# Attention tiles of four heads and four batches, paired scores, the scan behind the first shift, and norms folded into the weights

### What is the reference?

```python
scores = jnp.einsum('bhqd,bhkd->bhqk', q, k) / math.sqrt(dk)      # q and k from the same projection
sc = jax.nn.softmax(jnp.where(damb, scores, NEG), axis=-1)
sc = sc * smb * damb
distcum = jnp.cumsum(sc, axis=-1)
disttot = jnp.sum(sc, axis=-1, keepdims=True)
dist = jnp.sqrt(jnp.clip((disttot - distcum) * pos, 0.0, None))
te = jnp.clip(jnp.exp(dist * gamma), 1e-05, 100000.0)
scores = jnp.where(smb, scores * te, NEG)
scores = jax.nn.softmax(jnp.where(damb, scores, NEG), axis=-1)
out = jnp.einsum('bhqk,bhkd->bhqd', scores, v)
...
x = layernorm(query + concat @ oW.T + ob, ln1_g, ln1_b)
x = layernorm(x + relu(x @ w1.T + b1) @ w2.T + b2, ln2_g, ln2_b)  # layers 0 and 2
```

### What does the change do?

- A tile is now four heads of four batches: heads 0 to 3 sit on the first 64 of the contraction rows and heads 4 to 7 on the last 64. Tiles t and t+1 (t even) get their scores together, in every second round, from the two row halves into the two banks psS0 and psS1; each matmul contracts 64 rows and streams 256 columns. The same holds for the masks (twins is an identity stacked in both halves).
- Scores of a pair wait for the raw copies of both tiles before. The causal matmul stands ahead of the scores in TensorE's round, and ScalarE's raw copy moves from the round after into the tile's own round, behind the first exponential.
- VectorE's scan moves from the head of the round to behind the first shift and the first reciprocal.
- Gains and biases of all norms but the last are folded once, at the start, into kWT, vWT, w1T, centre_g and the bias columns; what the affine operation wrote is now written by the scale itself.
- kx is half as large, vx and the weighted values are laid out for the new tiles, and the weighted matmuls alternate between the two column halves.

```diff
-        kx = [sb(f"kx{n}", [P, H, TOK]) for n in range(L)]
+        kx = [sb(f"kx{n}", [P, HP, TOK]) for n in range(L)]
...
-                                sp.dma_start(kx[layer][rows, h, :], kh[rows, layer, :]).then_inc(kx_filled[layer], 16)
+                                sp.dma_start(kx[layer][rows, h % HP, :], kh[rows, layer, :]).then_inc(kx_filled[layer], 16)
...
+                return ap.unsqueeze(1).to_broadcast([S, BT, HP * S])
+
+            def halves(x):
...
             def scores(i, layer, c, t):
 
-                n = tile_no(i, layer, c, t)
-                after(pe, raw_done, n + 1 - 2)
+                if t % 2:
+                    return
+                n = tile_no(i, layer, c, t)
+                after(pe, raw_done, n)
                 if t == 0:
                     pe.wait_ge(done["key"], job_count(i, "key", layer, c))
                     pe.wait_ge(kx_filled[layer], line(i, 16 * H, 16 * H * (c + 1)))
                     if first(i, c):
                         pe.wait_ge(mask_ready, BT * (layer + 1))
-                nc.tensor.matmul(psS[t % 2][:], identb[:], mask_bias[:, layer], start=True, stop=False, skip_group_check=True)
-                for b in range(BT):
-                    tok = slice((t * BT + b) * S, (t * BT + b + 1) * S)
-                    last = nc.tensor.matmul(psS[t % 2][b * S:(b + 1) * S, :], kh[:, layer, tok], kx[layer][:, :, tok],
-                                            start=False, stop=True, skip_group_check=True)
-                last.then_inc(scores_ready, 1)
+                for x in range(2):
+                    half, own = halves(x)
+                    nc.tensor.matmul(psS[x][:], twins[half], over_batches(mask_bias[half, layer, own]),
+                                     start=True, stop=False, skip_group_check=True)
+                for j in range(BT):
+                    for b in range(BT):
+                        first_token = (t * BT + j * BT + b) * S
+                        tok = slice(first_token, first_token + S)
+                        for x in range(2):
+                            half, _ = halves(x)
+                            last = nc.tensor.matmul(psS[x][b * S:(b + 1) * S, j * HP * S:(j + 1) * HP * S], kh[half, layer, tok],
+                                                    kx[layer][half, :, tok], start=False, stop=True, skip_group_check=True)
+                            if (j, b) == (BT - 1, BT - 1):
+                                last.then_inc(scores_ready, 1)
 
             def causal(i, layer, c, t):
 
                 n = tile_no(i, layer, c, t)
+                x = t % 2
+                half, own = halves(x)
                 pe.wait_ge(shift1_done, n + 1)
-                nc.tensor.matmul(psS[t % 2][:], identb[:], causal_bias[:, BMASK[layer]], start=False, stop=True,
+                nc.tensor.matmul(psS[x][:], twins[half], causal_bias[half, BMASK[layer]], start=False, stop=True,
                                  skip_group_check=True).then_inc(causal_ready, 1)
 
...
-                for b in range(BT):
-                    for g in range(HP):
+                for g in range(HP):
+                    for b in range(BT):
                         last = nc.tensor.matmul(psO[b * S:(b + 1) * S, g * VW:(g + 1) * VW],
-                                                PT[t % 2][:, g, b * S:(b + 1) * S], vx[layer][:, t * BT + b, g, :],
+                                                PT[t % 2][:, g, b * S:(b + 1) * S], vx[layer][:, (t // 2) * HP + (g // 2) * BT + b, (t % 2) * 2 + g % 2, :],
                                                 start=True, stop=True)
                 last.then_inc(weighted_ready, 1)
...
-                        pe.wait_ge(affine_done, norm_no(i, 1, c, 1) + 1)
+                        pe.wait_ge(scaled, norm_no(i, 1, c, 1) + 1)
...
-                    nc.tensor.matmul(dst[:], centre[:], x1T[:] if layer == 2 else xT[:, layer], start=True, stop=False)
+                    nc.tensor.matmul(dst[:], centre_g[:, 1] if layer == 2 else centre[:], x1T[:] if layer == 2 else xT[:, layer],
+                                     start=True, stop=False)
...
                                             start=False, stop=(kind == "ff2"))
@@ -508,8 +540,8 @@
                 jobs(i, PARTS * r)
                 stage(i, r, 3, logitsT)
                 jobs(i, PARTS * r + 1)
+                stage(i, r, 0, causal)
                 stage(i, r, -1, scores)
-                stage(i, r, 0, causal)
                 jobs(i, PARTS * r + 2)
                 stage(i, r, 3, weighted)
 
...
+            nc.scalar.mul(cols[:, HKB, :], psT[:, 0:L], 0.5).then_inc(wT_done, 1)
+            for dst, src in ((cols[:, VB, :], psT[:, L:2 * L]), (cols[:, OB, :], psT[:, OB * L:OB * L + L]),
+                             (cols[:, BF2, :], psT[:, BF2 * L:BF2 * L + L]), (b1c[:, 0, :], psT[:, 8 * L:8 * L + FC]),
+                             (b1c[:, 2, :], psT[:, 8 * L + FC:8 * L + 2 * FC])):
+                nc.scalar.copy(dst, src).then_inc(wT_done, 1)
+            for dst, src, n, l in ((kWT[:, 2], kWT[:, 2], G1, 1), (vWT[:, 2], vWT[:, 2], G2, 0), (w1T[:, 0], w1T[:, 0], G1, 0),
+                                   (w1T[:, 1], w1T[:, 1], G1, 2), (centre_g[:, 0], centre[:], G1, 0),
+                                   (centre_g[:, 1], centre[:], G1, 1), (centre_g[:, 2], centre[:], G1, 2)):
+                nc.scalar.activation(dst, src, ACT.Copy, scale=cols[:, n, l:l + 1]).then_inc(wT_done, 1)
             act.wait_ge(wT_done, WT_DONE)
...
             def step(i, r):
                 stage(i, r, 2, roots)
-                stage(i, r, 1, keep_raw)
                 jobs(i, PARTS * r)
                 stage(i, r, 2, decays)
                 norms(i, PARTS * r)
@@ -663,6 +700,7 @@
                 norms(i, PARTS * r + 1)
                 stage(i, r, 3, probs)
                 stage(i, r, 0, exp1)
+                stage(i, r, 0, keep_raw)
                 jobs(i, PARTS * r + 2)
                 stage(i, r, 1, logs)
                 norms(i, PARTS * r + 2)
...
-                nc.vector.tensor_tensor(att[:, layer, t].rearrange("p (g e d) -> p g e d", g=HP, e=2),
-                                        att_parts[:, :, 0:2 * DK].rearrange("p g (e d) -> p g e d", e=2),
-                                        rden2[:, t].unsqueeze(3).to_broadcast([P, HP, 2, DK]), ALU.mult).then_inc(att_done, 1)
+                first_pair, own = t // 2 * 2, slice(t % 2 * D // 2, (t % 2 + 1) * D // 2)
+                nc.vector.tensor_tensor(att[:, layer, first_pair:first_pair + BT, own].rearrange("p j (h d) -> p j h d", h=HP),
+                                        per_j(att_parts[:, :, 0:DK]), per_j(rden2[:, t].unsqueeze(2).to_broadcast([P, H, DK])),
+                                        ALU.mult).then_inc(att_done, 1)
...
                 dve.wait_ge(rstd_done, n + 1)
-                after(dve, affine_done, n)
-                nc.vector.scalar_tensor_tensor(normed[:], centred[:], cols[:, bias, layer:layer + 1], rstd[:],
-                                               ALU.add, ALU.mult).then_inc(scaled, 1)
...
-            def affine(i, place, layer, c, which):
-
-                dve.wait_ge(scaled, norm_no(i, layer, c, which) + 1)
-                gain, bias = (G1, B1) if which == 1 else (G2, B2)
...
-                    dst = outT
-                    after(dve, stored, line(i, 16, 16 * c))
-                nc.vector.tensor_scalar(dst[:], normed[:], cols[:, gain, layer:layer + 1], cols[:, bias, layer:layer + 1],
+                    dst = normed
+                    after(dve, affine_done, line(i, 1, c))
+                nc.vector.scalar_tensor_tensor(dst[:], centred[:], cols[:, bias, layer:layer + 1], rstd[:],
+                                               ALU.add, ALU.mult).then_inc(scaled, 1)
...
+            def affine(i, place, layer, c, which):
+
+                if (layer, which) != (2, 2):
+                    return
+                dve.wait_ge(scaled, norm_no(i, layer, c, which) + 1)
+                after(dve, stored, line(i, 16, 16 * c))
+                nc.vector.tensor_scalar(outT[:], normed[:], cols[:, G2, 2:3], cols[:, B2, 2:3],
                                         ALU.mult, ALU.add).then_inc(affine_done, 1)
...
             def step(i, r):
 
-                stage(i, r, 1, scan)
                 stage(i, r, 0, max1)
                 stage(i, r, 1, den1_of)
                 stage(i, r, 0, shift1)
                 stage(i, r, 1, rden1_of)
+                stage(i, r, 1, scan)
                 norms(i, PARTS * r, 2, scale)
                 stage(i, r, 4, rden2_of)
...
                 n = tile_no(i, layer, c, t)
                 pool.wait_ge(scan_done, n + 1)
-                nc.gpsimd.tensor_tensor(W[t][:], W[t][:], decay[:, layer], ALU.mult).then_inc(decay_done, 1)
+                own = decay[:, layer, t % 2 * HP * S:(t % 2 + 1) * HP * S].unsqueeze(1).to_broadcast([P, BT, HP * S])
+                w = W[t][:].rearrange("p (j k) -> p j k", j=BT)
```

(82 more changed lines are left out.)

### What does the profiler show before the change?

How to read it: one execution, slowest core, us unless ns; L and a number is a source line. 1 busy time by engine, 2 the same in 40 slices (tenths; PEclk the granted TensorE clock), 3 DMA queues, 4 the chain that set the end, 5 groups by cost and what they waited for, 6 DMA issues and landing times.

```text
span 1278.5 us, 23638 instructions
## 1 busy us (share of the span) xinstructions
PE 1141.2 (89%) x6618; PEld 556.4 (44%) x6618; DVE 1140.3 (89%) x2105; ACT 1002.8 (78%) x1835; POOL 902.8 (71%) x993
## 2 busy tenths in 40 slices
PE   3777899999999999999999999999999999999866
PEld 2343444444444444444444444444444444444423
DVE  5867999999999999999999999999999999989661
ACT  1657888788888888888888889788887888888652
POOL 4847877777677777767776876867787776777360
PEclk9779999999999999999999999999999999999977
DMA  5000000000100000100010010001000001000000
GB/s 127 9 17 18 26 18 26 22 11 25 25 25 16 27 22 8 29 21 25 16 32 17 9 32 16 25 21 29 16 25 19 14 25 25 26 18 17 5 13 9
DMA packets 25112, 28.89 MB, mean 23 GB/s; under 512 B 10564, under 2 KB 12532, under 8 KB 25076
## 3 DMA queue, kind: packets, MB, share of 16 engines
q1 hardware_dynamic: 20424, 26.89, 7.8%
q10 hardware_dynamic: 4652, 1.57, 0.7%
HBM read 10.87 MB, written 4.98 MB: 12 GB/s over the span
## 4 chain that ended last, share of the span: by engine, by line
PE 38%; DVE 23%; issue 14%; ACT 10%; POOL 8%; DMA 4%; SPq 1%; DVEq 0%; POOLq 0%; ACTq 0%
PE psJ L483 8%; POOL tree L907 7%; PE psJ L492 7%; PE psS L414 5%; PE psO L440 4%; DVE W L736 4%; DVE neg L757 4%; DVE W L753 3%; DMA xT<-in_x 3%; PE psT L381 3%; DVE normed L786 2%; PE psJ L490 2%; DVE E L728 2%; ACT vx L607 2%; DVE neg L721 2%
## 5 line engine op out<-in xcount | busy, mean ns | idle before, releaser
L915 POOL TENSOR_TENSOR W<-W,decay 128x512 f32<-128x512 f32 x192 | 244.2, 1272 | 100.8 <-DVE W L736 100.8
L907 POOL TENSOR_TENSOR tree<-tree 128x128 f32<-128x128 f32 (+1 forms) x384 | 285.9, 744 | 30.1
L736 DVE TENSOR_TENSOR_SCAN W<-E,keep 128x512 f32<-128x512 f32 x192 | 283.3, 1475 | 5.2 <-ACT E L558 5.2
L907 POOL TENSOR_TENSOR tree<-E 128x256 f32<-128x256 f32 x192 | 168.6, 878 | 153.4 <-ACT E L558 152.9
L922 POOL TENSOR_TENSOR W<-W,rden 128x512 f32<-128x512 f32 x192 | 200.4, 1044 | 43.3 <-DVE rden L746 39.0
L414 PE MATMUL psS<-kx,kh 128*64 128x512 f32 x768 | 211.2, 629 | 0.0
L440 PEld LDWEIGHTS psO<-vx,PT 128*64 128x64 f32 x3072 | 157.9, 140 | 112.6 <-issue 104.9
L440 PE MATMUL psO<-vx,PT 128*64 128x34 f32 x3072 | 179.6, 229 | 4.8 <-ACT PT L587 2.4
L558 ACT ACTIVATE E<-E 128x512 f32<-128x512 f32 x192 | 120.6, 628 | 63.9 <-DVE E L728 63.5
L569 ACT ACTIVATE W<-W,small 128x512 f32<-128x512 f32 x192 | 138.3, 720 | 37.7 <-POOL W L922 36.1
L483 PE MATMUL psJ<-xfT,w1T 128*128 128x512 f32 x256 | 133.6, 616 | 28.8 <-DVE xfT L815 28.8
(11 more groups left out here) (86 smaller groups left out, 1628.5 us busy)
## 6 DMA issues: line engine op xcount, KB each, us to landing
kx<-kh SPq DMA_DIRECT2D x384, 32.0 KB, 1.9
xT<-in_ctx SPq DMA_DIRECT2D x16, 256.0 KB, 2.6
xT<-in_x SPq DMA_DIRECT2D x16, 256.0 KB, 2.6
out<-outT SPq DMA_DIRECT2D x16, 256.0 KB, 2.0
skew<-hidden ACTq DMA_DIRECT2D x1, 768.0 KB
hT<-skew ACTq DMA_DIRECT2D x2, 384.0 KB, 5.4
kx<-in_L_xattn_w SPq DMA_DIRECT2D x1, 512.0 KB, 3.8
w1T<-in_L_xattn_w SPq DMA_DIRECT2D x1, 512.0 KB, 5.5
```

Source lines behind the costliest of these rows:

```text
L736: nc.vector.tensor_tensor_scan(W[t][:, ::-1], E[t][:, 1:H * S + 1][:, ::-1], keep[:, BMASK[layer]][:, ::-1], 0.0, ALU.add, ALU.mult).then_ ...
L907: nc.gpsimd.tensor_tensor(tree[k][:], src[:, :, 0:half], src[:, :, half:2 * half], ALU.add).then_inc(tree_step, 1)
L915: nc.gpsimd.tensor_tensor(W[t][:], W[t][:], decay[:, layer], ALU.mult).then_inc(decay_done, 1)
```

### What were the times without the change?

| what | value |
|---|---|
| time, median of 3 | 1289.16 us (1288.38 to 1293.93) |
| profiled execution: its time, its span | 1280.63 us, 1278.5 us |
| busy over the span: TensorE (PE), VectorE (DVE), ScalarE (ACT), GpSimd (POOL) | 1141.2 (89%), 1140.3 (89%), 1002.8 (78%), 902.8 us (71%) |
| chain that ended last | PE 38%, DVE 23%, issue 14%, ACT 10%, POOL 8%, DMA 4% |
| 300 to 900 us: tiles scanned | 98, so 600 / 98 = 6.12 us a tile |
| the same stretch, busy: PE, DVE, ACT, POOL | 564.34, 571.64, 505.35, 451.50 us; granted clock 1.00 |
| 50 to 110 us: PE busy and granted clock | 49.17 of 60 us, 0.82 |
| score matmuls (psS<-kx,kh), 768, four to a tile | 211.2 us busy; one tile's four span 1.08 us |
| mask matmul and causal matmul, one each to a tile | 0.379 and 0.390 us each |
| scan, mean over the whole run | 1.475 us |
| VectorE from the scan's end to the next last sum, means of 300 to 900 us | rden2 0.174, attend 0.287, logits 0.679, max2 0.686, shift2 0.733, max1 0.661 us |
| norm: scale, and affine (xfT, yT, x1T, outT), 300 to 900 us | 40 scales at 0.710; affines: 17 xfT 0.722, 8 yT 0.929, 8 x1T 0.547 us, and 8 outT 0.718 |
| tree sums, mean of each: 256, 128, 64 elements | 0.856, 0.805, 0.685 us |

### Faster or slower?

Slower: a run takes 10.4% more time than it did.

The changed kernel takes 1424.62 us (1423.24 to 1426.94, 4 runs) beside 1291.06 us for the kernel before (1288.38 to 1293.93, 4 runs). The ratio is 1.1036, 95% interval 1.1003 to 1.1069: 10% slower. The profiled execution took 1423.96 us with a span of 1422.0 us.

What follows compares the result with a forecast made beforehand. The prediction took a loop of waits through GpSimd, closed by the moved scan, as the bound: 6.4 us a light round, mean near 6.5, so 192 x 0.4 = 75 us more, plus setup; 1360 us, 8 in 10 between 1315 and 1400.

Steps and rivals of the forecast that it cites:

- light rounds: Steady rounds without key and value jobs: rise from 5.1 to 5.4 us to 6.4 us, set by the waits through GpSimd.
- VectorE's part: VectorE's share of the loop: last sum 0.21, shift 0.69, reciprocal 0.19, scan 1.22, together 2.3 us.
- The loop and its members: Moved scan closes waits through GpSimd: last sum, shift, reciprocal, scan, decay, division, tree sums in one round, 6.4 us.
- the savings on TensorE and VectorE: About 100 to 120 us of TensorE, about 50 us of VectorE; none expected at the end.
- the mean round: Mean over twelve rounds, about two with key and value jobs: near 6.5 us, 192 x 0.4 = 75 us more in all.
- GpSimd's part: GpSimd's share of the loop: decay 1.27, division 1.04, tree sums 0.73 and 0.86, together 3.9 us.
- handing over: Passing between VectorE and GpSimd within the loop: some 0.2 us a round.
- The longest round: One of about two in twelve with key and value jobs, over 7 us: stays near its length.
- The other round over 7 us: Second of about two in twelve with key and value jobs: also stays near its length.
- The setup: Work before the steady rounds: adds a few us.
- The clock: TensorE's idle time may lower its granted clock, as at the start (0.82); no time given.
- the four quarters of the array: TensorE's quadrants run together, so a pair's scores take what one tile's take now, halving 211.2 us.

### Why the direction was right and the size was not

**The main cause, and it was predicted.** The loss is the moved scan. With that one line moved in the kernel before, the time is 1418.62 us beside 1286.48 us (ratio 1.102), as much as with the whole change (1.104). With only the scan put back in the changed kernel it is 1317.45 us. Behind the last sum and the first shift, the scan closes a loop within one round: tree sums, last sum, first shift, reciprocal, scan, decay product, division, tree sums. GpSimd's decay product waited 425.3 us for the scan (100.8 us before). A light round, one without a long job, took 5.1 to 5.4 us and takes 6.47 to 6.60 now. With the first shift put ahead of the last sum, and so out of the loop, light rounds got shorter by just what VectorE's part did, 0.46 us, though the whole gained less than 1% (1415.54 us), as the long rounds grew. The loop and its members were the prediction's theory, and that the savings on TensorE and VectorE would not reach the end was right too.

**The step that failed: the size of the mean round.** The prediction gave light rounds 6.4 us and the mean round 6.5 us, 75 us more and 1360 us in all, with a range up to 1400. The measured mean is 81.8 / 12 = 6.82 us, and (6.82 - 6.5) x 192 = 61 us is nearly all of the 65 us that were missed. In the 16 groups of twelve rounds it comes from four terms.

- **The addition, some 24 us.** Ten rounds of 6.4 us and the two long ones of before (7.20 and 8.33) make 79.5 us, a mean of 6.6 and not 6.5.
- **The loop, some 25 us.** The shorter rounds have a mean of 6.56 and not 6.4 us. GpSimd's part was put at 3.9 us and takes 4.35 to 4.47 us from the decay product's start to the last tree sum's end; VectorE's was put at 2.3 and takes 2.01, since its instructions overlap by some 0.1 us where one follows another, and handing over takes 0.1 and not 0.2. So two errors the other way hid most of the first. GpSimd's part was summed with short operations, because scan and tree sums no longer run side by side. True for the scan, but now the tree sums run beside the second shift, and one of them stretches there: in one round the first tree sum took 1.18 instead of 0.73 us, in the next the pair took 1.19 instead of 0.86. The Trainium skill ("GPSIMD Engine Reference", Key points) says that GpSimd shares its SBUF interfaces with VectorE and contends with VectorE instructions that have two SBUF inputs. The trace agrees: the second shift reads W and neg2 from SBUF, and its mean went from 0.728 to 1.111 us.
- **The longest round, some 22 us.** It was to stay near its length and went from 8.33 to 9.7 us in the mean. With the scan alone moved it stayed at 8.3; in the changed kernel the maximum comes late, as a pair's scores wait for the raw copy just before, which had no term in the sum. That adds about 1.0 us at full clock (9.0 to 9.2 us), and a lower clock adds up to 1.3 us more in others.
- **The other round over 7 us, some 10 us the other way.** It was to stay and came down from 7.20 to the loop's length. With the scan alone moved, one round of twelve stayed at 7.5 us, so here the relief of TensorE and VectorE did show.

The setup, put at "a few us", took 6 us more (first maximum at 37.03 instead of 30.83 us); the 1360 us has no room for it, since 1289 and 75 make 1364 already.

**What the pairs cost by themselves.** A pair fills both score banks at once, so it has to wait until ScalarE has copied the tile just before. In the kernel before, with the causal matmul and the raw copy placed as in the change but scores still single, this wait alone costs 4.8% (1354.41 us beside 1291.61 us for the new order without it). The cheaper matmuls and the folded norms bring back some 3%, so with the scan in front the rest of the change still stands at +2.2%, a fifth of it the longer setup. In the changed kernel little of this is seen, since rounds bound by the loop have time for it, all but the longest: costs that share slack don't add (10.2% for the moved scan alone, 5.3% for the wait with the new order, 10.4% for the whole change). The Trainium skill ("TensorEngine Tiling (Array Packing)", PSUM Bottleneck) says that tiling speeds up TensorE but not the emptying of PSUM. Here that held in this form: score matmuls fell by 90 us, while 192 raw copies take what they took (110.1 us before, 112.4 now), and the mask matmuls' idle time for them went from 5.8 to 86.7 us.

**The clock** was named as a further risk. The granted clock fell from 1.00 to 0.93 between 300 and 900 us, where TensorE's busy time fell from 564 to 487 of 600 us. It is no main cause: with the scan in front it is 0.99 in that stretch and the kernel is still 2% slower, and with the scan alone moved the loss is all there at 0.96. Light rounds don't follow it: the one from 711.95 us has the length of the loop, 6.47 us, though a pair's scores took 1.99 us in it where they take 1.09 at full clock. The longest rounds do. Of the changed kernel's fourteen from 200 us on, six had the key projection ahead of them in 1.12 to 1.13 us and lasted 9.03 to 9.18 us; eight had it in 1.71 to 2.07 us and lasted 9.68 to 10.41. That makes some 8 us of the 134 us, an estimate from these rounds alone; no run holds the clock fixed.

### What carries over to other kernels?

In a software pipeline with fixed orders, follow each moved stage around until it comes back to itself, count how many rounds the loop spans, and add up all its members at the lengths they have beside their new neighbours; that sum is the shortest round, whatever the busy shares say. Filling both banks of a double buffer in one go turns it into a single buffer: price the wait for the later bank before counting the cheaper matmuls. If a change joins independent parts, try each part alone, as here the good part and the bad one sat in separate lines.

### What was unexpected in the hardware?

- The weighted-value matmuls, 3072 of 128x34 in both kernels, went from 179.6 to 135.0 us busy, and a tile's sixteen from 0.91 to 0.66 us at full clock. The change lets neighbours alternate between the two column halves; that this order is the reason was not isolated.
- Sixteen score matmuls of a pair (64 rows, 256 columns each) span 1.09 us at full clock, as long as a single tile's four of before (all rows, 512 columns each, 1.08 us). That is twice the columns in the same time, so if a column takes as long as before, twice as many of them ran side by side, as the prediction supposed of the four quarters of the array.
- VectorE's second shift lengthens beside GpSimd: 0.69 us alone, 1.11 us in the mean now, up to 1.28 us. Which instruction pays changes. In one round the shift (from 709.23 us, 1.16 us) started beside the division, which kept its 1.04 us, and the first tree sum behind it took 1.18 us; in the next it started with that tree sum (716.39 us), which kept its 0.73 us, the shift took 1.27 us, and the pair behind took 1.19. The scan, now without a neighbour on GpSimd, went from 1.475 to 1.173 us.
